# Two attention branches in one block instead of two, with overlaid buffers and moved transfers, on eight cores

**Trace summary.** How to read it: one execution, slowest core, us unless ns; L and a number is a source line. 1 busy time by engine, 2 the same in 40 slices (tenths; PEclk the granted TensorE clock), 3 DMA queues, 4 the chain that set the end, 5 groups by cost and what they waited for, 6 DMA issues and landing times.

```text
span 911.1 us, 30489 instructions; the slowest of 8 cores (900.6 to 911.1 us)
## 1 busy us (share of the span) xinstructions
PE 736.7 (81%) x10528; PEld 467.9 (51%) x10528; DVE 575.9 (63%) x974; ACT 565.8 (62%) x1132; POOL 375.3 (41%) x333
## 2 busy tenths in 40 slices
PE   2938888775789788889998989888898888888884
PEld 1513333333455555556565656655565556565662
DVE  3826575405577657567776777766786677667652
ACT  0304555665567557557878777677766777677642
POOL 9403122123445436335554454534554354434330
PEclk9758999997799889889999999999998999999897
DMA  3265000002466546446445564546544465434420
GB/s 92 76 112 158 2 2 2 2 2 84 137 184 167 133 104 165 122 122 179 135 141 144 144 184 130 146 124 169 151 129 134 131 178 139 120 91 127 112 66 13
DMA packets 90637, 103.64 MB, mean 114 GB/s; under 512 B 10868, under 2 KB 80500, under 8 KB 90228
## 3 DMA queue, kind: packets, MB, share of 16 engines
q1 hardware_dynamic: 90488, 101.69, 41.1%
HBM read 24.06 MB, written 1.55 MB: 28 GB/s over the span
## 4 chain that ended last, share of the span: by engine, by line
PE 27%; issue 12%; ACT 11%; DMA 10%; DVE 8%; SPq 5%; POOL 3%; ACTq 1%; DVEq 0%; POOLq 0%
PE pqk L1180 5%; DMA vb<-va 5%; PE pattn L1236 3%; PE pscore L1210 3%; DMA swp<-raw 3%; PE pqk L1189 3%; PE pqk L1255 3%; SPq L724 2%; ACT sq L1049 2%; DMA rinv<-rinvc 2%; PE px L1255 2%; POOL rot L818 2%; DVE swp L896 1%; ACT rinvc L1065 1%; POOL prob L822 1%
## 5 line engine op out<-in xcount | busy, mean ns | idle before, releaser
L818 POOL TENSOR_TENSOR rot<-rot,swp 128x640 f32<-128x640 f32 (+5 forms) x96 | 145.1, 1511 | 147.1 <-DVE swp L896 144.4
L822 POOL TENSOR_TENSOR prob<-prob,rec 128x320 f32<-128x320 f32 (+2 forms) x96 | 114.0, 1188 | 219.6 <-DVE rec L925 219.6
L907 DVE SCALAR_TENSOR_TENSOR qkn<-rinv,rot 128x640 f32<-128x640 f32 (+5 forms) x96 | 90.6, 944 | 72.7 <-DMA rinv<-rinvc 36.9
L411 ACT ACTIVATE a_work<-a_pS 128x544 f32<-128x544 f32 x128 | 76.1, 623 | 88.9 <-PE a_pS L455 88.1
L896 DVE TENSOR_TENSOR swp<-swp,table 128x640 f32<-128x640 f32 (+5 forms) x96 | 92.4, 962 | 45.1 <-DMA swp<-raw 44.8
L1236 PE MATMUL pattn<-probt,va 64*64 64x32 f32 x1856 | 72.8, 229 | 35.9 <-DMA vb<-va 34.9
L1236 PEld LDWEIGHTS pattn<-probt,va 64*64 64x64 f32 x1856 | 62.0, 138 | 77.0 <-issue 77.0
L1045 ACT ACTIVATE raw<-pqk,scales 128x320 f32<-128x320 f32 (+5 forms) x96 | 49.9, 520 | 73.5 <-PE pqk L1180 70.2
L355 DVE TENSOR_REDUCE a_halfmax<-a_pG 128x1 f32<-128x512 f32 x102 | 66.3, 687 | 45.4 <-PE a_pG L438 44.2
L1189 PE MATMUL pqk<-sq,consts 128*64 128x320 f32 (+5 forms) x384 | 73.7, 458 | 23.5 <-ACT sq L1049 21.9
L1180 PE MATMUL pqk<-x_high,wqk_high 128*128 128x320 f32 (+5 forms) x192 | 74.1, 386 | 18.3 <-DVE x_low L851 6.8
(11 more groups left out here) (156 smaller groups left out, 1620.1 us busy)
## 6 DMA issues: line engine op xcount, KB each, us to landing
swp<-raw SPq DMA_DIRECT2D x112, 160.0 KB
rinv<-rinvc SPq DMA_DIRECT2D x112, 160.0 KB, 2.9
vb<-va SPq DMA_DIRECT2D x52, 192.0 KB, 3.0
raw_w<-in_w_qk SPq DMA_DIRECT2D x48, 128.0 KB, 2.7
vb<-va SPq DMA_DIRECT2D x32, 128.0 KB, 2.6
raw_w<-in_w_v SPq DMA_DIRECT2D x24, 128.0 KB, 2.8
wo<-in_w_oB SPq DMA_DIRECT2D x24, 128.0 KB, 2.5
swp<-raw SPq DMA_DIRECT2D x16, 192.0 KB
```

Source lines behind the costliest of these rows:

```text
L411: nc.scalar.activation(prob[:, n % NPROB, :].rearrange("p (c n) -> p c n", c=C), chunks((pS0, pS1)[n % 2]), ACT.Exp, scale=SCALE_A).then_i ...
L818: nc.gpsimd.tensor_tensor(rot[:, u % 2, :, 0:n], rot[:, u % 2, :, 0:n], swp[:, u % 2, :, 0:n], ALU.add).then_inc(rotated, 1)
L822: nc.gpsimd.tensor_tensor(prob_view(u), prob_view(u), by_column(rec, u), ALU.mult).then_inc(prob_ready, 1)
L907: nc.vector.scalar_tensor_tensor(qkn[:, q:k + 1:k - q, lo:hi], rinv[:, u % 2, :, 0:n], 1e12, rot[:, u % 2, :, 0:n], ALU.min, ALU.mult).the ...
```

**Starting point.**

| what | value |
|---|---|
| time, median of 3 | 911.94 us (911.93 to 914.01) |
| profiled execution, its own time | 912.68 us |
| span of its slowest core (of the cores: 900.6 to 911.1) | 911.1 us |
| PE, DVE, ACT, POOL busy | 81%, 63%, 62%, 41% |
| chain that ended last, by engine | PE 27%, issue 12%, ACT 11%, DMA 10%, DVE 8%, SPq 5%, POOL 3% |
| of that chain, DMA `vb<-va` | 5% |

**Task.**

```python
xn = _layernorm(x)                                     # x: (4, 1024, 128)
# first branch: q, k, v from xn, rotary on q and k, 16 heads of size 8
scores = einsum('bqhd,bkhd->bhqk', q, k) / sqrt(8)
coefs = where(causal, softmax(scores), 0.0)            # softmax over all keys, then the mask
a = (coefs @ v).reshape(B, S, H) @ w_o.T
# second branch, six layers
for i in range(6):
    h = attn_layer(shift_tokens(h), Wqkv[i], ...) + h  # l2-normalised q, k; rotary; window of 32 keys back
    h = ffn_layer(shift_tokens(h), ...) + h            # layernorm, W1, a * gelu(gate), W2
out = x + a + h                                        # h starts as xn
```

**Patch.** Both branches' programs are put one behind the other on each engine, in one block. The second branch's constants, split weights, split tokens and streams (`prologue_buffers`) lie where early buffers of the first (`early_buffers`) lay. The six weight splits of layer 0 are done within the last group of the first branch, after steps `kt` 0, 1, 2 and 4; VectorE goes on to the preparation of layer 0 as soon as it has finished with the first branch. On the transfer side: the stacks of groups 2 and 3 are issued behind the maxima row of group 0; each move `vb<-va` is issued one slot earlier; and the inversion of the first branch's denominators (`invert_denominators`, `A_NORMALISE`) is moved from layer 0 to the last layer. A table load of ScalarE at the second block's start is dropped.

```diff
+FIRST_SPLITS = ((0,), (1,), (2,), (), (3, 4, 5), (), (), ())
@@ first branch, sync
-            for g in range(1, NG):
-                for part in range(3):
-                    part_to_stacks(part, g, group_heads(g))
+            for part in range(3):
+                part_to_stacks(part, 1, group_heads(1))
...
                 if g == 0:
-                    load_next(sp)
+                    for later in range(2, NG):
+                        for part in range(3):
+                            part_to_stacks(part, later, group_heads(later))
+                    load_next()
@@ first branch, gpsimd (scalar: the same with split_high)
+                    if g == NG - 1:
+                        for k in FIRST_SPLITS[kt]:
+                            split_low(k)
@@ second branch
+        LAST_LAYER = C * NP * (L - 1)
+        DEN_OUT, DEN_IN, DEN_INVERT, INV_OUT = LAST_LAYER - 8, LAST_LAYER - 6, LAST_LAYER - 4, LAST_LAYER - 2
+        INV_IN, A_NORMALISE = (range(LAST_LAYER + n, LAST_LAYER + n + 4 * NG, 4) for n in (0, 2))
...
-            return C * NP * (l - 1) + NP + SPLIT_SLOTS[n] if l else max(n - 2, -1)
+            return C * NP * (l - 1) + NP + SPLIT_SLOTS[n] if l else -1
@@ second branch, sync
+                if at == 0:
+                    move_tile(f, 0, 0)
                 if at == 1:
-                    move_tile(f, 0, 0)
                     move_tile(f, 0, 1)
-                if at == 2:
                     move_tile(f, 0, 2)
                     move_ends(f, 0)
-                if 3 <= at < 6:
-                    move_tile(f, 1, at - 3)
-                if at == 6:
+                if 2 <= at < 5:
+                    move_tile(f, 1, at - 2)
+                if at == 5:
                     move_ends(f, 1)
@@ second branch, vector (scalar too, ahead of the first split)
+            for ready in early_free:
+                dve.wait_ge(*ready)
@@ second branch, scalar
-            nc.scalar.preload_act_table_set(EXP_LN_SET)
-            act.wait_ge(pool_init, 1)
+            act.wait_ge(layer_eps_set, 1)
             act.wait_ge(const_in, 48)
@@ second branch, tensor
             pe.wait_ge(const_in, 48)
-            pe.wait_ge(pool_init, 1)
...
                 if new is not None:
                     project_qk(new)
+                if s == 0:
+                    pe.wait_ge(*first_over)
@@ build
+        with nc.Block() as block:
+            @block.tensor
+            def _(pe):
+                of_first[4](pe)
+                of_layers[4](pe)
```

More of the change, by code:

```diff
@@ L162, in load_first, with early_buffers, first_attention @@
     sp.dma_start(first["y"][:, :], a["x_t"]).then_inc(first["last_in"], 16)
-def branch_a(nc, x, wA, cA, cA_misc, part_scr, xnt, oa, load_next):
+def early_buffers(nc):
+    shapes = {"a_w": [P, 5 * D], "a_rope": [P, 2, S], "a_xtok": [P, KT, D], "a_xc": [P, KT, D], "a_sq": [P, KT, D]}
+    with ExitStack() as ctx:
+        return [ctx.enter_context(nc.sbuf_tensor(n, s, F32)) for n, s in shapes.items()] + [
+            ctx.enter_context(nc.sbuf_tensor("a_parts", [P, 2, 3, S], BF16))]
+def first_attention(nc, sem, early, x, wA, cA, cA_misc, part_scr, xnt, oa):
+    w, rope, xtok, xc, sq, parts = early
     with ExitStack() as ctx:
@@ L170, in branch_a @@
         ps = lambda n: ctx.enter_context(nc.psum_tensor(n, [P, 2 * BANK], F32))
-        sem = lambda n: ctx.enter_context(nc.semaphore(n))
         misc = sb("a_misc", [P, CONSTS_A])
@@ L175, in branch_a @@
         v_others = misc[:, 3 * P + KT:3 * P + KT + 1]
[L176 to L180, removed]
         total, mean, var, rstd, lnvar = (sb(n, [P, KT]) for n in ("a_total", "a_mean", "a_var", "a_rstd", "a_lnvar"))
@@ L185, in branch_a @@
         cos_part, sin_part, rest = (work[:, n * 2 * S:(n + 1) * 2 * S].rearrange("p (k n) -> p k n", k=2) for n in range(3))
-        parts = sb("a_parts", [P, 2, 3, S], BF16)
         qs = sb("a_qstack", [P, HA * W], BF16)
@@ L215, in branch_a @@
         acc_taken = sem("a_acc_taken")
-        block = ctx.enter_context(nc.Block())
         NDMA_STACK = 16 * 2 * len(TERMS_Q)
@@ L239, in branch_a, with sync @@
         first_tile = lambda t: (pG, pS1, pacc, pS0)[t % GROUP]
-        @block.sync
-        def _(sp):
+        def sync(sp, load_next):
             sp.dma_start(xtok[:, :, :], x.rearrange("(t p) d -> p t d", p=P)).then_inc(x_in, 16)
@@ L281, in _, with gpsimd @@
                 if g == 0:
-                    load_next(sp)
-        @block.gpsimd
-        def _(pool):
+                    for later in range(2, NG):
+                        for part in range(3):
+                            part_to_stacks(part, later, group_heads(later))
+                    load_next()
+        def gpsimd(pool, split_low):
             nc.gpsimd.memset(epsc[:, :], EPS).then_inc(eps_set, 1)
@@ L315, in _, with vector @@
                                                 mask[:, 0:TW[kt]], ALU.mult).then_inc(masked, 1)
-        @block.vector
-        def _(dve):
+                    if g == NG - 1:
+                        for k in FIRST_SPLITS[kt]:
+                            split_low(k)
+        def vector(dve):
             bc = lambda t: t[:, :].rearrange("p (t o) -> p t o", o=1).broadcast_to([P, KT, D])
@@ L367, in _, with scalar @@
                     dve.nop().then_inc(m_ready, 1)
-        @block.scalar
-        def _(act):
+        def scalar(act, split_high):
             nc.scalar.preload_act_table_set(EXP_LN_SET)
@@ L412, in _, with tensor @@
                                              ACT.Exp, scale=SCALE_A).then_inc(exped, 1)
+                    if g == NG - 1:
+                        for k in FIRST_SPLITS[kt]:
+                            split_high(k)
             take_acc(NG - 1)
-        @block.tensor
-        def _(pe):
+        def tensor(pe):
             pe.wait_ge(const_in, 16)
@@ L536, in _, with prologue_buffers, layers @@
             values(NG - 1, KT - 1)
-def branch_b(nc, first, w_qk, w_v, w_o, w_1, w_2, xnt, oa, den_scr, inv_scr, out):
+        return sync, gpsimd, vector, scalar, tensor, (parts_out[2], 32), (v_ready, 1), (rotated, 2), (acc_taken, NG)
+def prologue_buffers(nc, ctx):
+    sb = lambda n, s, d=F32: ctx.enter_context(nc.sbuf_tensor(n, s, d))
+    mask, identb, epsc = sb("mask", [P, 2, STRIP, KB], BF16), sb("identb", [P, P], BF16), sb("epsc", [P, 3])
+    wqk = [sb(f"wqk_{n}", [P, NP, 2 * P], F32R) for n in ("high", "low")]
+    wv = [sb(f"wv_{n}", [P, NP * P], F32R) for n in ("high", "low")]
+    xs = [sb(f"x_{n}", [P, 2, WIN + MOST_CH], F32R) for n in ("high", "low")]
+    xa, xb = sb("xa", [P, 2, SLOTS + 1]), sb("xb", [P, SLOTS + 1])
+    return mask, identb, epsc, wqk, wv, xs, xa, xb
+def layers(nc, sem, first, prologue, early_free, first_over, w_qk, w_v, w_o, w_1, w_2, xnt, oa, den_scr, inv_scr, out):
+    mask, identb, epsc, wqk, wv, xs, xa, xb = prologue
     with ExitStack() as ctx:
@@ L551, in branch_b @@
         origin_flag = consts[:, CONSTS - 1:CONSTS]
[L552 to L561, removed]
         raw, swp = sb("raw", [P, 2, 2, MOST_TN]), sb("swp", [P, 2, 2, MOST_TN])
@@ L591, in branch_b @@
         w_high, w_split, x_high, x_split = sem("w_high"), sem("w_split"), sem("x_high"), sem("x_split")
-        pool_init, dve_init = sem("pool_init"), sem("dve_init")
+        layer_eps_set, pool_init, dve_init = sem("layer_eps_set"), sem("pool_init"), sem("dve_init")
         projected, raw_ready, squared = sem("projected"), sem("raw_ready"), sem("squared")
@@ L608, in branch_b @@
             sem(n) for n in ("den_out", "den_in", "inv_ready", "inv_out", "inv_in", "a_normed"))
-        block = ctx.enter_context(nc.Block())
-        DEN_OUT, DEN_IN, DEN_INVERT, INV_OUT, INV_IN, A_NORMALISE = 4, 5, 7, 9, range(10, 10 + 4 * NG, 4), range(12, 12 + 4 * NG, 4)
+        LAST_LAYER = C * NP * (L - 1)
+        DEN_OUT, DEN_IN, DEN_INVERT, INV_OUT = LAST_LAYER - 8, LAST_LAYER - 6, LAST_LAYER - 4, LAST_LAYER - 2
+        INV_IN, A_NORMALISE = (range(LAST_LAYER + n, LAST_LAYER + n + 4 * NG, 4) for n in (0, 2))
         HALF = P // 2
@@ L683, in branch_b, with sync @@
         ups = lambda f: (px, pq, py[f % 2])
-        @block.sync
-        def _(sp):
+        def sync(sp):
             def load_out(l, i):
@@ L701, in load_down @@
                 sp.dma_start(w2[:, l % 2, :, :], w_2[l].rearrange("(j p) d -> p j d", p=P)).then_inc(ffw_in, 16)
-            for k in splits_of(-1):
+            for k in range(RING, NS):
                 for part in range(PARTS):
-                    load_raw(k + RING, part)
+                    load_raw(k, part)
             def swap(u):
@@ L763, in _ @@
                 f, at = s // NP, s % NP
+                if at == 0:
+                    move_tile(f, 0, 0)
                 if at == 1:
-                    move_tile(f, 0, 0)
                     move_tile(f, 0, 1)
-                if at == 2:
                     move_tile(f, 0, 2)
                     move_ends(f, 0)
-                if 3 <= at < 6:
-                    move_tile(f, 1, at - 3)
```

(88 more changed lines are left out.)

**Predicted.** The prediction took TensorE to bound most of the span, with the change acting where it stands still. Savings of 8.5 + 9 + 17 = 34.5 us gave 877.5 us, range 862 to 893.

**Outcome.** Change in run time: -4.8%.

The kernel after the change takes 870.76 us (median of 4 runs, 867.17 to 873.76) against 912.98 us before (4 runs); the ratio is 0.9522, 95% interval 0.9464 to 0.9581, so 44 us less by the ratio (38 to 49). The profiled execution took 872.05 us, its span is 870.5 us on the slowest core, and its cores lie between 863.0 and 870.5 us.

The account below looks back on a forecast made before the run.

Parts of the forecast that it names:

- The maxima row: Group 0's maxima row: issued behind only group 1's stacks, first scores come near 61.5 us, 8.5 us saved.
- The passage between the branches: Between the blocks: TensorE's 6.6 and 4.1 us idle go, about 1.5 us lost to splits on ScalarE; net 9 us.
- The moves into `vb`: In the layers: one slot earlier removes 15 waits, 32.9 us; scores' waits take back about half; 17 us gained.
- the inversion: Moving the inversion of the first branch's denominators to the last layer was counted as nothing.
- The forecast's way to end slower: Splits delay the last group; earlier moves hold SyncE's queue, 0.5 us per slot over 96 slots: 920 us; slower: 0.03.

**Why the prediction was right in size and wrong in one of its three parts.**

877.5 us was forecast, with a range of 862 to 893, and 870.8 was measured. The direction and the total held; the make-up of the sum held in the first place, was too small in the second, and in the third rested on a mean that hid the cause, and so gave to the moves alone what either of two edits brings.

A slot, below, is the time from one `sq<-pqk` of ScalarE to the next: 96 slots, numbered from 0, 16 to a layer. Lengths of slots and stretches are means of the eight cores of a profiled execution.

**The maxima row, forecast 8.5 us.** The prediction said that the first scores waited only because SyncE was still issuing the stacks of groups 2 and 3. From turned maxima to first scores took 14.4 us before and 4.8 after; with the old order of the stacks alone put back it was 13.8 us again, and the kernel took 882.1 us instead of 870.8. So 9 to 9.5 us by the stretch; the 2 to 5 us by which the times differ further are not explained. One detail was too narrow: the prediction read the core of the trace, where the row is issued 3.6 us after the maxima and lands 7.9 us after its last issue. On the four odd cores it was issued only 8.2 to 9.0 us after them and landed 1.2 to 5.8 us after its last issue. The backlog of the stacks' transfers is the same; it shows in one place or the other.

**The passage between the branches, forecast 9 us net.** It was to remove TensorE's 6.6 us wait for the split tokens and 4.1 us for a low weight part, at a price of 1.5 us for splits within the last group. The stretch from first scores to the first projection of layer 0 fell by 5.7 us, which is those 6.6 us less about 1 us of price. But slots 0 to 7 fell by 9.1 us, not by 4.1. The undersized term is the layer's start: before, TensorE had stood still for 6.6 us, and its first slots ran at the lower clock level. The first four matmuls of squared sums show it, before and, below, after:

```profile
215.63 1.55 PE L1189 MATMUL pqk<-sq,consts 128*64 128x384 f32 x4 [1.05 <-ACT sq L1049]
```

```profile
200.57 0.87 PE L1204 MATMUL pqk<-sq,consts 128*64 128x384 f32 x4 [1.33 <-ACT sq L1066]
```

The granted clock was 0.75 from 205 to 235 us before and 1.00 in the same stretch after: half the time at 1.2 GHz against all of it at 2.4 GHz. On the core traced before it was 0.50 in two stretches: from 209.6 to 219.9 us, within and behind the standstill of 6.6 us, and from 230.1 to 236.9 us, behind the wait of 4.1 us:

```profile
230.22 0.66 PE L1180 MATMUL pqk<-x_high,wqk_high 128*128 128x384 f32 x1 [4.12 <-POOL wqk_low L809]
```

From the first projection to the end of slot 2 passed 28.0 us before and 19.1 us after. TensorE was busy there for 20.3 us over 147 matmuls before, and for 14.5 us over 147 matmuls after. So 5.8 us go with the clock and 4.1 us are the known wait, less about 1 us of new waits for `qkn`. The Trainium skill, "TensorE: Matmul & The Clock Gate", Part 1, says that "the default state is throttled, and activity releases the throttle"; the trace agrees, with 0.50 behind each of the two waits and 1.00 in the stretch without one. An idle engine was priced at its idle time alone. In all, the passage gave 15 us (5.7 + 9.1), and the kernel in which only the stacks' order and the passage were left of the change took 887.8 us against 912.4, 24 us less: 9.5 and 15. No run undid the passage alone or parted its edits (one block, the early splits, the dropped table load). In the trace before, the 6.6 us end with VectorE's preparation of the tokens, which fills 206.7 to 212.2 us, so nothing there points to the table load.

**The moves into `vb`, forecast 17 us, and the inversion, forecast nothing.** The prediction read 32.9 us of waits in 15 places as 2.2 us each, said that one slot earlier removes them, that half would be taken back by scores waiting for `qkn`, and that moving the denominators' inversion counts as nothing. The waits did go (34.9 us to none) and the waits for `qkn` did rise (14.3 to 29.3 us). The step that failed is the mean of 2.2 us, and with it the nothing for the inversion. Four waits between 280 and 407 us made up 19.2 of the 32.9 us, up to 6.9 us each, in four slots of 12 to 16 us where 6 to 7 is usual; the other eleven had a mean of 1.2 us. TensorE's waits for `vb` from 280 to 407 us, before:

```profile
PE pattn L1236 <- DMA vb<-va: 19.2, 4, 6.9
```

The runs showed two causes where the prediction saw one:

- The four long waits come from the broadcast of reciprocals that stood ahead of the moves in SyncE's queue. With the moves put back alone the kernel took 868.2 us, as fast as the change; with the inversion put back alone 872.5 us; with both put back 887.8 us. Either edit cures most of it: with the inversion left in layer 0, the earlier moves brought 14 us of the 19 (ratios 0.9735 and 0.9580), and moving the inversion brought all of it by itself. With both put back but the four broadcasts narrowed to 32 of 544 columns, it took 870.6 us; the same number of transfers and the same products were left, only the bytes went.
- The short waits are worth nothing: they are gone in the changed kernel and present (15.1 us) in the one with the moves put back, and both take the same time (ratios 0.9522 and 0.9520). There the half that the prediction kept was too much: scores wait for `qkn` instead, 29.3 us against 16.6.

That 17 us were forecast for this part and about 19 measured is luck: half of a total of many equal waits was counted, and what came was the cure of four long ones.

**The main cause of the measured 42 to 44 us** is thus threefold: about 19 us from four broadcasts of reciprocals that no longer stand ahead of the moves in layers 0 and 1 (887.8 us against 868 to 871), about 15 us from the passage, about 9 us from the maxima row. They sum to 43.

**Why the broadcast held others up.** It carries 272 KB, against 128 to 192 KB of the moves behind it, but its source begins with a dimension of four, and on one core its 128 packets ran with 3.4 in flight on average for 4.8 us. Issued as four transfers, one for each source row, they ran 2.1 us with 7.7 in flight; over all 32 broadcasts of each kernel it was 3.2 to 3.9 against 5.1 to 11.4. The kernel with the inversion and the moves both put back went from 887.8 to 873.6 us with it. The Trainium skill, "DMA: Bandwidth & Descriptors", section "Why a DMA increments its semaphore by 16 and not by 1", says that the number of engines of a transfer is the largest one, up to 16, that divides the outermost dimension of both its sides. For the single transfer that would be 4, and the trace agrees: never more than 4.0 in flight on average. For each of the four it would be 16; the trace shows more than 4, up to 11.4, and not the number of engines itself. Whether the moves waited on those same engines is not shown, as no trace here names the engine of a packet.

**What was given back.** The change pays for the inversion in the last layer: slots 72 to the end are 7.1 us longer than before, with one wait of scores for `qkn` of 5.5 us behind the first broadcast there. Slots 24 to 71 are 3.8 us longer. In the other runs with early moves they are 2.5 and 2.8 us longer than before (the stacks' order put back; the inversion put back), and in the five with late moves between 1.1 us shorter and 3.0 us longer. So the earlier place of the moves may cost something there, but one run with late moves lies among those with early ones, and the cause stays open.

**The forecast's way to end slower**, that earlier moves hold SyncE's queue by 0.5 us a slot over 96 slots, did not come true: over slots 24 to 71 it was 3.8 us in 48 slots, 0.08 us a slot.

**What to carry to other kernels.**

Never price a wait by its mean: list its longest occurrences and look at what was issued just ahead of each on the same queue. A transfer whose outermost dimension is small, as here a broadcast from four rows, can hold up everything queued behind it out of proportion to its bytes; split it so that each part spreads over the partitions, or issue it where nothing behind it is urgent. Where an engine restarts after a standstill, add to the idle time what the following microseconds lose at the lower clock.

**What the runs showed of the hardware.**

- One transfer of 272 KB with an outermost source dimension of 4 ran its packets for 4.8 us, 3.4 in flight; as four transfers of 32 partitions, 2.1 us and 7.7 in flight. In seven kernels with single transfers, 224 of them, the average in flight of one lay between 2.9 and 4.0; in 32 split ones it was never under 5.1. While a single one ran, the total DMA rate was not exhausted: 153 GB/s and a busy share of 0.63 between 295 and 298 us, against 229 GB/s and 1.02 between 298 and 302 us.
- A standstill of 5.7 us from 294.6 us was followed by a granted clock of 0.55 (298 to 302 us) and 0.73 (302 to 308 us), mixtures of the levels of 1.2 and 2.4 GHz; on that core slot 11 took 13.3 us, its neighbours 6.9 us each, for a wait of 5.7 us.
- The same backlog of transfers took two shapes. Before, SyncE reached the maxima row 2.8 to 3.6 us after the turned maxima on the even cores and 8.2 to 9.0 us after on the odd ones, and the row's landing took 5.2 to 9.8 us and 1.2 to 5.8 us. With the backlog gone, all eight cores showed 0.5 us and then, behind 3.2 us of issuing, 1.1 to 1.2 us.
